# Maxima of the first attention as a second product, its residual on GpSimd, and a new order of the work

## The edit

The negated maxima go to a tile of their own, `nm1`, zero but for 16 rows, written once instead of four times over; each scores product is followed by a second one into the same PSUM that adds them. The gate tanh(g) is multiplied into the mask of the values (`rowgate`), ahead of the products. The addition to x moves from VectorE to GpSimd (`a_residual`) and is a plain sum. The third part of the routing weights comes straight out of a subtraction, six operations instead of seven. The queue of input DMAs and the lists of all engines have new numbers; TensorE has 20 `keep_warm` instead of 22.

```diff
+        rowgate = sb("rowgate", [P, 2])
+        nm1 = m1.take([2, 2 * P], F16)
...
# SyncE's list of DMAs
-                (rows_in, (0, 1, 4)),
-                (keys_in, (2, 7)),
-                (early_in, (3,)),
-                (weights_in, (8, 10, 11)),
-                (context_in, (9,)),
-                (head_query, (6, 14, 17, 19)),
-                (head_out, (12, 16, 18, 21)),
-                (rope_in, (15,)),
...
-                (halves_in, (20,)),
-                (bias_in, (5,)),
+                (rows_in, (0, 1, 2)),
+                (keys_in, (3, 5)),
+                (early_in, (4,)),
+                (weights_in, (8, 9, 10)),
+                (context_in, (7,)),
+                (head_query, (6, 14, 16, 21)),
+                (head_out, (12, 15, 19, 20)),
+                (rope_in, (17,)),
...
+                (halves_in, (18,)),
+                (bias_in, (11,)),
...
# GpSimd
+                g.wait_ge(tanh_done, 1)
+                g.tensor_scalar(rowgate[:, :], rowhalf, gT[:, 0:1], None, ALU.mult).then_inc(a_vz, 1)
...
-                                rowhalf.unsqueeze(1).unsqueeze(3).broadcast_to([P, 8, 2, 8]),
+                                rowgate[:, :].unsqueeze(1).unsqueeze(3).broadcast_to([P, 8, 2, 8]),
...
+            def a_residual(t, p):
+                g.wait_ge(a_att, 2 * t + 2)
+                g.tensor_tensor(xs[:, t, :], xs[:, t, :], att1[:, p].rearrange("p h i -> p (h i)"), ALU.add).then_inc(a_x, 1)
...
-                g.tensor_tensor(cres[:, p, 1], cres[:, p, 0], cpart[:, p, 0, 8:16], ALU.subtract).then_inc(e_cc, 1)
-                g.wait_ge(e_cc, 7 * t + 6)
-                g.tensor_copy(cpart[:, p, 0:3, 16:24], cres[:, p, 1].unsqueeze(1).broadcast_to([P, 3, EXPERTS])).then_inc(e_cc, 1)
+                g.tensor_tensor(cpart[:, p, 0:3, 16:24], rest, cpart[:, p, 0:3, 8:16], ALU.subtract).then_inc(e_cc, 1)
...
+                (a_residual, (18, 23, 31, 37)),
...
# ScalarE
-                a.activation(qM[96:112, p].rearrange("p b h g n -> p (b h) (g n)"),
-                             bank[3][0:16, 0:2 * P].unsqueeze(1).broadcast_to([16, 4, 2 * P]),
-                             ACT.Copy, scale=-1.0 / (S_Q * S_K)).then_inc(a_nm, 1)
+                a.activation(nm1[96:112, p], bank[3][0:16, 0:2 * P], ACT.Copy, scale=-1.0 / (S_Q * S_K)).then_inc(a_nm, 1)
...
# TensorE
-                        last = pe.matmul(bank[4 + j % 2][:, c * D:(c + 1) * D], kM[:, p, b, j % 2, 2 * c:2 * c + 2, :].rearrange("p k n -> p (k n)"),
-                                         qM[:, p, b, j % 2].rearrange("p g n -> p (g n)"), start=True, stop=True)
+                        into = bank[4 + j % 2][:, c * D:(c + 1) * D]
+                        kept = kM[:, p, b, j % 2, 2 * c:2 * c + 2, :].rearrange("p k n -> p (k n)")
+                        pe.matmul(into, kept, qM[:, p, b, j % 2].rearrange("p g n -> p (g n)"), start=True, stop=False)
+                        last = pe.matmul(into, kept, nm1[:, p], start=False, stop=True)
...
-                (f_trans, (80, 86, 92, 101)),
+                (f_trans, (74, 83, 91, 99)),
...
# VectorE
+                v.memset(nm1[:, :, :].rearrange("p a n -> p (a n)").bitcast(F32), 0.0)
...
-                v.scalar_tensor_tensor(xs[:, t, :], att1[:, p].rearrange("p h i -> p (h i)"), gT[:, 0:1], xs[:, t, :],
-                                       ALU.mult, ALU.add).then_inc(a_x, 1)
```

More of the change, by code:

```diff
@@ L142, in build @@
         vbd = sb("vbd", [P, TILES, 2, 2, P], F16)
-        ARENA = 28740
+        ARENA = 28996
         arena = sb("arena", [P, ARENA])
@@ L358, in build @@
         comb = m4.take([2, 8])
-        cres = m4.take([2, 2, 8])
+        cres = m4.take([2, 8])
         cT16 = m4.take([2, P], BF16)
@@ L545, in a_values @@
                     g.wait_ge(ld_ctx, 16)
-                    g.wait_ge(a_vz, 4)
+                    g.wait_ge(a_vz, 5)
                 if t >= 2:
@@ L666, in e_comb @@
                 g.tensor_scalar(comb[:, p], th4[:, p], 1.0, None, ALU.add).then_inc(e_cc, 1)
-                g.wait_ge(e_cc, 7 * t + 1)
+                g.wait_ge(e_cc, 6 * t + 1)
                 g.tensor_tensor(comb[:, p], comb[:, p], half4[:, p], ALU.mult).then_inc(e_cc, 1)
-                g.wait_ge(e_cc, 7 * t + 2)
+                g.wait_ge(e_cc, 6 * t + 2)
                 g.tensor_copy(cpart[:, p, 0:3, 0:8], comb[:, p].unsqueeze(1).broadcast_to([P, 3, EXPERTS])).then_inc(e_cc, 1)
[L671 to L675, removed]
-                g.tensor_tensor(cres[:, p, 1], cres[:, p, 0], cpart[:, p, 0, 8:16], ALU.subtract).then_inc(e_cc, 1)
-                g.wait_ge(e_cc, 7 * t + 6)
-                g.tensor_copy(cpart[:, p, 0:3, 16:24], cres[:, p, 1].unsqueeze(1).broadcast_to([P, 3, EXPERTS])).then_inc(e_cc, 1)
+                g.wait_ge(e_cc, 6 * t + 3)
+                g.tensor_tensor(cres[:, p], comb[:, p], cpart[:, p, 0, 0:8], ALU.subtract).then_inc(e_cc, 1)
+                g.wait_ge(e_cc, 6 * t + 4)
+                rest = cres[:, p].unsqueeze(1).broadcast_to([P, 3, EXPERTS])
+                g.tensor_copy(cpart[:, p, 0:3, 8:16], rest).then_inc(e_cc, 1)
+                g.wait_ge(e_cc, 6 * t + 5)
+                g.tensor_tensor(cpart[:, p, 0:3, 16:24], rest, cpart[:, p, 0:3, 8:16], ALU.subtract).then_inc(e_cc, 1)
             def e_low(c):
@@ L719, in _ @@
[L719 to L736, removed]
+                (rstd(g, ln1), (1, 3, 6, 12)),
+                (normalise(g, ln1, a_qh), (2, 4, 8, 14)),
+                (a_qnlow, (5, 9, 17)),
+                (zero_values, (7,)),
+                (a_values, (10, 13, 15, 26)),
@@ new lines, in _ @@
+                (a_residual, (18, 23, 31, 37)),
+                (a_keys_late, (11, 19)),
+                (bias_scale, (21,)),
+                (bias_parts, (24, 29, 32)),
+                (router_weights, (64,)),
+                (rstd(g, ln2), (20, 28, 35, 41)),
+                (normalise(g, ln2, f_tr), (22, 30, 38, 44)),
+                (f_rparts, (27, 34, 40, 47)),
+                (b2_scale, (25,)),
+                (f_xbias, (45, 48, 49, 53)),
+                (zero_blocks, (16, 33)),
@@ new lines, in _ @@
+                (f_round, (42, 46, 52, 57)),
+                (l_keys, (39, 36, 43)),
+                (rstd(g, ln3), (50, 54, 59, 61)),
+                (l_values, (55, 51, 56)),
+                (b2_parts, (58, 60, 67)),
+                (l_plow(0), (62, 65, 70, 75)),
+                (l_plow(1), (63, 66, 71, 76)),
+                (l_clow(0), (68, 73, 78, 82)),
+                (l_clow(1), (69, 74, 79, 83)),
+                (rstd(g, ln4), (72, 77, 81, 86)),
+                (e_comb, (80, 84, 89, 93)),
@@ L738, in _ @@
+                (e_low(0), (85, 90, 94, 97)),
+                (e_low(1), (87, 91, 95, 98)),
+                (e_low(2), (88, 92, 96, 99)))
         @block.scalar
@@ L937, in e_tanh @@
                 if t >= 2:
-                    a.wait_ge(e_cc, 7 * t - 13)
+                    a.wait_ge(e_cc, 6 * t - 11)
                 a.activation(th4[:, p], dif4[:, p], ACT.Tanh).then_inc(e_th, 1)
@@ L997, in _ @@
[L997 to L1000, removed]
+                (k_high, (0, 5)),
+                (a_qevac, (1, 3)),
+                (gates, (2,)),
+                (absolute_sum, (10, 15, 22)),
+                (a_nmax, (4, 11, 20, 29)),
+                (a_exps(0), (6, 13, 23, 32)),
+                (a_exps(1), (7, 14, 24, 35)),
+                (a_exps(2), (8, 16, 26, 38)),
@@ new lines, in _ @@
+                (a_exps(3), (9, 17, 27, 39)),
+                (a_oevac, (12, 19, 30, 41)),
+                (u_out, (18, 34, 47, 59)),
+                (v_out, (21, 37, 49, 63)),
+                (ternary_out, (28, 33, 46)),
+                (wa_high, (25, 40, 51, 67)),
+                (wb_high, (31, 44, 55, 71)),
+                (f_xevac, (36, 43, 52, 60)),
+                (f_silu(0), (42, 48, 54, 62)),
+                (f_silu(1), (45, 50, 58, 66)),
+                (f_hevac, (53, 57, 68, 76)),
@@ L1001, in _ @@
+                (l_keys_high, (56, 65)),
+                (normalise(a, ln3, l_tr), (61, 69, 77, 85)),
+                (l_tevac, (64, 72, 80, 87)),
+                (l_qevac(0), (70, 78, 84, 91)),
+                (l_qevac(1), (74, 82, 88, 97)),
+                (l_nmax, (79, 86, 94, 103)),
+                (l_values_high, (73, 75)),
+                (l_exps(0), (81, 90, 100, 108)),
                 (l_exps(1), (83, 93, 101, 109)),
@@ L1003, in _ @@
                 (l_revac(0), (92, 102, 112, 116)),
-                (l_revac(1), (94, 103, 113, 123)),
+                (l_revac(1), (95, 104, 113, 120)),
                 (l_chigh(0), (96, 105, 114, 124)),
[L1006 to L1012, removed]
+                (l_chigh(1), (98, 107, 117, 125)),
+                (w2_high, (111, 130)),
+                (normalise(a, ln4, e_tr), (106, 115, 126, 140)),
+                (e_tevac, (110, 119, 129, 142)),
+                (e_tanh, (121, 131, 141, 149)),
+                (e_silu(0), (118, 127, 137, 146)),
```

(120 more changed lines are left out.)

144 lines of the change are left out of this document (5 added, 139 removed).

## The computation

```python
# first block: 32 query heads, 8 key/value heads, head size 8, keys = values = ctx
scores = einsum('bkgsd,bktd->bkgst', qh, kh) / sqrt(8)
x = x + tanh(g_xattn[0]) * softmax(scores) @ vh
# second: a gated feed-forward on weights rounded to -1, 0, 1 and rounded activations
x = x + tanh(g_ffn[0]) * L0_ffn(layernorm(x))
# third: latent cross attention, 16 heads;  fourth: 8 experts, the best 2 by router score
x = x + tanh(g_xattn[1]) * L1_xattn(layernorm(x), ctx)
x = x + tanh(g_ffn[1]) * L1_ffn(layernorm(x))     # gates = softmax(top_k(scores, 2))
```

## The kernel as it stood

| | |
|---|---|
| median of 3 runs | 143.19 us (143.08 to 143.34) |
| the profiled execution's own time | 143.28 us |
| its span on the slowest core | 141.5 us (the cores: 140.3 to 141.5) |
| busy, TensorE | 126.7 us (90%) |
| busy, VectorE | 117.8 us (83%) |
| busy, ScalarE | 108.7 us (77%) |
| busy, GpSimd | 94.4 us (67%) |
| chain that ended last, by engine | PE 61%, DMA 21%, SPq 7%, ACT 4%, issue 3%, POOL 2%, DVE 1% |
| transfer of the table `rope` | 640 KB; 16.99 MB in all on its queue |

### One profiled run, no edit

The page is one execution under the profiler, slowest core; times in us unless marked ns, Lnnn a source line. Parts: engine busy times, 40 slices in busy tenths (PEclk is TensorE's granted clock), DMA queues, the critical chain, the costliest instruction groups (busy, mean ns, idle before and its releaser), DMA issues.

```text
span 141.5 us, 4774 instructions; the slowest of 8 cores (140.3 to 141.5 us)
## 1 busy us (share of the span) xinstructions
PE 126.7 (90%) x1854; PEld 96.4 (68%) x1858; DVE 117.8 (83%) x281; ACT 108.7 (77%) x210; POOL 94.4 (67%) x166
## 2 busy tenths in 40 slices
PE   0897799968989799899999899989999999999992
PEld 0354445543654566677988788857899989999981
DVE  6677978999988999989989899969998989885521
ACT  3122999999989986688769899979798985946820
POOL 3565383899376778799663737588448569588750
PEclk9999999999999999999999999999999999999999
DMA  3799999999999950000082920000000000010111
GB/s 112 155 208 299 362 332 321 251 241 359 233 266 220 288 212 8 5 0 7 0 306 107 325 87 5 0 5 0 5 2 5 2 5 0 0 44 0 42 37 37
DMA packets 4342, 17.29 MB, mean 122 GB/s; under 512 B 520, under 2 KB 1928, under 8 KB 3168
## 3 DMA queue, kind: packets, MB, share of 16 engines
q1 hardware_dynamic: 4320, 16.99, 40.8%
HBM read 16.46 MB, written 0.52 MB: 120 GB/s over the span
## 4 chain that ended last, share of the span: by engine, by line
PE 61%; DMA 21%; SPq 7%; ACT 4%; issue 3%; POOL 2%; DVE 1%; DVEq 0%
DMA arena<-in_WCO 21%; PE bank L1447 11%; PE bank L1481 10%; PE bank L1390 8%; PE bank L1273 5%; PE bank L1212 5%; PE bank L1238 3%; PE bank L1378 2%; PE bank L1070 2%; PE bank L1322 2%; POOL arena L703 2%; PE bank L1051 2%; SPq L431 2%; PE bank L1358 1%; PE bank L1080 1%
## 5 line engine op out<-in xcount | busy, mean ns | idle before, releaser
L1447 PE MATMUL bank<-arena,w1T 128*128 128x128 f16 x264 | 16.3, 219 | 0.1
L1447 PEld LDWEIGHTS bank<-arena,w1T 128*128 128x128 f16 x264 | 15.2, 98 | 0.3 <-issue 0.2
L1481 PE MATMUL bank<-w2T,arena 128*128 128x256 f16 x132 | 15.2, 272 | 0.0
L687 POOL TENSOR_TENSOR arena<-arena 128x512 f16<-128x512 f32 (+1 forms) x12 | 13.1, 1104 | 2.9 <-ACT arena L970 2.8
L212 POOL TENSOR_TENSOR arena<-arena,half 128x1 f32<-128x1 f32 x16 | 9.1, 571 | 8.9 <-DVE arena L201 8.8
L703 POOL TENSOR_TENSOR arena<-arena 128x512 f16<-128x512 f32 x8 | 9.4, 1187 | 7.5 <-ACT arena L904 7.3
L958 ACT ACTIVATE arena<-bank,late 128x128 f32<-128x128 f32 x44 | 12.7, 374 | 1.9 <-DVE arena L1867 1.5
L1481 PEld LDWEIGHTS bank<-w2T,arena 128*128 128x128 f16 x132 | 12.8, 98 | 1.4
L1649 DVE TENSOR_REDUCE arena<-bank 128x8 f32<-128x512 f32 x16 | 10.6, 684 | 2.2 <-PE bank L1117 2.2
L1273 PE MATMUL bank<-arena,wA 128*128 128x128 f16 x192 | 12.2, 219 | 0.0
L1273 PEld LDWEIGHTS bank<-arena,wA 128*128 128x128 f16 x192 | 11.3, 98 | 0.5
(11 more groups left out here) (216 smaller groups left out, 364.9 us busy)
## 6 DMA issues: line engine op xcount, KB each, us to landing
arena<-in_WCO SPq DMA_DIRECT2D x3, 1152.0 KB, 20.4
arena<-in_w SPq DMA_DIRECT2D x3, 1024.0 KB, 13.2
arena<-in_DC SPq DMA_DIRECT2D x3, 576.0 KB, 20.7
arena<-in_w1T SPq DMA_DIRECT2D x1, 1408.0 KB, 6.8
arena<-in_w2T SPq DMA_DIRECT2D x1, 1408.0 KB, 7.1
w2T<-in_WCO SPq DMA_DIRECT2D x1, 1152.0 KB, 31.0
rope<-in_rope SPq DMA_DIRECT2D x1, 640.0 KB, 24.9
w1T<-in_DC SPq DMA_DIRECT2D x1, 576.0 KB, 26.3
```

The source lines that it names most:

```text
L687: g.tensor_tensor(hs[:, p, 1, part], hf[:, p, part], hs[:, p, 0, part], ALU.subtract).then_inc(e_hs, 1)
L1447: last = pe.matmul(bank[HID4[(p + c) % 2]][:, (j - j0) * P:(j - j0 + 1) * P], w1T[:, wp, k, j * P:(j + 1) * P], xT4[:, p, xp, k, :], start ...
L1481: last = pe.matmul(bank[OUT4[t]][:, 0:D], hs[:, p, hp, j * P:(j + 1) * P], w2T[:, wp, j, :], start=False, stop=(j == EB - 1 and n == 2))
```

## Measured

Run time went up by 3.3%.

| | before | after |
|---|---|---|
| median | 143.26 us (143.08 to 143.45, 4 runs) | 148.46 us (146.88 to 149.72, 4 runs) |
| median of the runs that are compared | 143.26 us (4 runs) | 148.06 us (146.88 to 148.86, 3 runs) |
| ratio of these, 95% interval | 1 | 1.033 (1.024 to 1.041) |
| profiled execution, its slowest core | 143.28 us, 141.5 us | 148.86 us, 147.1 us |
| fastest and median core in it | 140.3 and 140.5 us | 142.8 and 144.2 us |

The changed kernel is 5.2 us slower, 4.8 us by the runs that are compared. These, here and in the experiments, leave out every execution over 1.5% above the fastest of its kernel or with one die at a lower clock.

The account below looks back on a forecast made before the run. The prediction took ScalarE, VectorE and the DMAs to bound the first attention, TensorE from 60 us on. About 2 us of relief, half taken back by added products, left about 1 us: 142.2 us, range 140.6 to 143.9.

Parts of the forecast that it names:

- Relief of the first attention: Up to 40 us: ScalarE spared 2.5 us, VectorE 2.1 us, input 2.3 us; about 2 us of relief in sum.
- The term for the input: First attention's chain: moving the table `rope` behind the weight transfer that ends it relieves the DMAs by 2.3 us.
- The added products take back half: First attention: 32 more TensorE products, 3.5 us, partly in idle time, take back half of about 2 us of relief.
- The rival that I named: The 3.5 us of products delay folding and feed-forward products on TensorE: 144.2 us; slower by over 0.2% had chance 0.26.
- TensorE reaches its full stretch about 1 us earlier: TensorE, full from 60 us on, gets to that stretch about 1 us earlier, after the added products take back half the relief.
- The rest is unchanged: Behind the point where TensorE reaches its full stretch, the kernel's time was to stay as before, leading to 142.2 us.

## Review

### Why the prediction was wrong

Forecast: 142.2 us, 1 us faster, with 140.6 to 143.9 us as the range. Measured: 148.46 us against 143.26, 5.2 us slower. (Other kernels are compared with 148.06 us, the median of three of its four runs.) The main cause is the new order, the numbers by which each engine works through its list of functions, and not the length of what the new functions do. From the third block's first scores to the end, where the new work is one operation less a tile, every core takes at least 68.1 us instead of 65.0. With the old work in the new order all eight cores took 68.9 us there; with the new work in the old order four cores took 65.0 to 65.1 us again, and the other four were longer by stops that are told of below. In the profiled executions the median core lost 3.7 us (140.5 to 144.2), and the slowest, which sets the time, 5.6 us (141.5 to 147.1). The median core's loss is 1.3 us of a late start and 2.3 us from the third block's first transpose on; what the first attention gained, 0.7 us, the stage behind it lost.

**Relief of the first attention: the operations right, their worth too high.** I had said that ScalarE, VectorE and the input are short between 30 and 40 us, and that the smaller copy of the maxima spares ScalarE 0.63 us a tile. The copy takes 371 ns instead of 1,012, and the addition on GpSimd 636 ns, as estimated. Yet from the first transpose to the end of the last quotient the stage got shorter by 0.7 us only, 36.1 instead of 36.8. The term for the input, 2.3 us from loading the table `rope` behind the folding weights, was misread: the chain of the slowest core ran through that transfer, but TensorE waited for it 0.7 us on core 0, 0.3 us on core 6, and on six cores the profile shows no wait for it. Waits of core 0 from 30 to 60 us in the kernel before:

```profile
PE bank L1070 <- DMA arena<-in_WCO: 0.7, 1, 0.7
```

**"The added products take back half": wrong.** Without the 32 products the stretch from the first transpose to the third block's took 52.5 us, with them 52.6. They lie in time in which TensorE has to wait anyway, though they keep it busy 2.1 us (estimated: 3.5). The rival that I named, slower because of these products, had the direction and not the cause. Where the products do cost is 40 us further on, through the stops below.

**"TensorE reaches its full stretch about 1 us earlier": wrong.** I read the diff's numbers of the first block as if the inputs were there in time. VectorE's new list puts the third tile's statistics, which need the third transfer of x, ahead of the first tile's queries, and the input queue brings the identity matrix, without which no transpose can start, behind that transfer. The first transpose started at 7.2 to 9.2 us by core instead of 6.6 to 7.1. With the queue alone put back it started at 7.9 to 9.8 us; with the statistics moved back as well, at 6.6 to 7.3. But that kernel took 148.27 us and was no faster: TensorE then waited 1.0 to 2.2 us for the keys on six cores, and stopped for nothing shown at 47 to 50 us on four. What the attention gained, 0.7 us, the feed-forward behind it took back: 16.4 instead of 15.7 us to the third block. VectorE is busy 9.2 of 10 us there, before 9.6; what exactly stands behind those 0.7 us is not isolated.

**"The rest is unchanged": wrong, and the largest error.** I weighed operations and left the lists, some 700 numbers, out of the sum. From the third block's first scores to the end all cores took 65.0 us before, and 68.1 at best in the changed kernel. Of these 3.1 us, 1.4 are given back by an earlier start of the scores. The trace names part of it: VectorE does the low part of w1, 1.62 us, before a sum for which TensorE then waits 1.0 to 1.4 us, and the copies of b2's rows, 1.40 us, before an addition for which it waits 0.7 us. Moving three functions back brought the fourth block from 45.5 to 44.3 us, and put a new wait of 1.3 us into the third, so that 67.6 us were left of the 68.1.

**Not seen at all: stops of TensorE and the clock behind them.** On five of eight cores TensorE stopped for 0.3 to 1.7 us inside a batch of products that has no wait, at 83 to 86 us, just after the load of the last expert weights had ended. It went on 2.2 to 2.7 us after a 16 KB instruction transfer had begun. With that load held back by some 10 us no core stopped, all took the same 68.1 us, that transfer came 0.8 to 4.2 us earlier, and the kernel took 147.00 us. So the stop needs the load, and the instruction transfer is what fits it; when the transfer was asked for, no record shows. The Trainium skill ("Runtime: NRT & Kernel Launch", section "Instruction fetch mechanics") says that an engine's instructions are refilled in 16 KiB blocks of 256 by a DMA queue of its own, and that the cost is mostly hidden. The size agrees with this trace, 16 KB a transfer; hidden it was in the kernel before, and here it was not on five cores. This part of the loss takes the added products and not the new order: the new work in the old order had such stops on four cores (0.2 to 1.2 us), and three kernels without the added products, one in the old order and two in the new, had none on any core. The order can remove them, though: with three late functions moved back no core stopped there. Behind the longest stop, 1.68 us, the clock fell from 2.4 to 1.2 GHz for 3.4 us, which makes that core the slowest at 147.1 us. The Trainium skill ("TensorE: Matmul & The Clock Gate", section "Part 1: The HAM clock gate") gives these same two levels, and the rows agree: 24 products took 2.17 us instead of 1.55.

**The two halves don't add up either.** New work with the old numbers took 147.11 us, old work with the new numbers 154.56, both together 148.06, neither 143.26. With the old numbers the addition on GpSimd kept VectorE waiting 2.7 us and TensorE 2.4 us, and five cores had the lower clock behind it. As I read it, a set of numbers fits one set of durations, and each other set meets new waits. With four functions moved, the identity matrix loaded earlier and the load of the last expert weights held, all waits and stops found together, the kernel still took 146.69 us, since two waits came back elsewhere. 3.5 us of the loss stay, and their cause is open in part: 1.3 us is the new wait in the third block, and on the slowest core another 1.9 us lie in the first attention, with late keys and the lower clock at 11 us (39.5 us there, the median core 37.6).

**The range.** It ended 0.6 us above the time before. For a change of all lists of a kernel whose engines are 67 to 90% busy, that was far too narrow on the slow side: the changed kernel and all nine variants of it were slower than before, by 2.4 to 7.4%.

### What to carry to other kernels

A hand-made order of in-order engines is a part of the kernel as much as its operations: before you cost the operations of a change, go through each engine's new list and ask of every function that moved up what it waits for, and of every long one what stands behind it. A new order is judged by the slowest core, as waits for transfers and stops behind a bulk load fall differently on each; compare a stage over all cores. Where it takes the same on all of them, 65.0 us here and 68.1 once the stops were gone, the difference is the order's own cost. A wait of 1.7 to 2.6 us on TensorE can cost another 1.7 us through the clock.

### What the runs showed of the hardware

A batch of matmuls without a wait can stop in the middle: 0.3 to 1.7 us just behind a 1.4 MB load, and up to 2.6 us at 50 us, under the input stream, in the kernel with three functions moved back. These stops depend on where in the stream of instructions they fall: leaving out 64 instructions of TensorE 50 us earlier made them vanish as fully as holding the load did.

The clock fell behind idle times of TensorE of 1.7 to 2.7 us, and behind two shorter ones close together, 1.4 to 2.0 us in sum, each time for 3.4 us, or twice as long on three cores with the old work in the new order. An idle time of that length doesn't always bring it. Behind the same wait of 2.4 us it fell on five cores and not on the other three, which then were 1.6 us shorter in that stage; behind waits of 2.5 and 2.6 us for the keys it fell on two cores, and on a third, with 2.6 us too, it did not. In 20 executions of the kernel before no core had such a drop.
